# A decoder layer with routed experts: groups of 14 and 14 tiles, seven pieces begun in the front, ranks ahead of the residual addition, and the last quad stored by tiles

## The diff under test

The groups are cut at tile 14 instead of 16. This gives 15 and 15 pieces instead of 16 and 14. Six pieces instead of four are front pieces, and a seventh is begun in the front's last step; the first two use the bank `pXQ` for both transpose and product and are copied by ScalarE in step 7. In each step the ranks on TensorE, and `pick`, `row_all` and `ridx` on VectorE, come ahead of the second residual addition. The count and tables of both groups are made inside the front, as soon as the group's last quad is ranked. GpSimd waits for normalized rows by tile. The last routed quad is gathered, added and stored tile by tile. The diff, cut to its core:

```diff
-GROUP_QUADS = [range(4), range(4, ROUTED)]
-GROUP_TILES = [range(quads[0] * TQ, (quads[-1] + 1) * TQ) for quads in GROUP_QUADS]
+GROUP_TILES = [range(14), range(14, ROUTED * TQ)]
+GROUP_END = [(ts[-1] // TQ) for ts in GROUP_TILES]
...
-FRONT_PIECES = 4
+EARLY = 2
+FRONT_PIECES = EARLY + 4
...
         def by_vector(n):
-            return n < FRONT_PIECES or n % 2 == 0
+            return EARLY <= n < FRONT_PIECES or n >= FRONT_PIECES and n % 2 == 0
...
         def t_bank(n):
-            return [pXQ, pCK][n % 2] if n < FRONT_PIECES else [pXQ, pCK, pS, pO][n % 4]
+            if n < EARLY:
+                return pXQ
+            m = n - EARLY
+            return [pXQ, pCK][m % 2] if m < 4 else [pXQ, pCK, pS, pO][m % 4]
...
# SyncE: the last stores
-            sp.wait_ge(res_out, 16 * NQ)
+            for j in range(TQ):
+                t = (ROUTED - 1) * TQ + j
+                sp.wait_ge(last_done, j + 1)
+                sp.dma_start(out[:, t, :], xres[:, t, :]).then_inc(res_out, 16)
+            sp.wait_ge(res_out, 16 * (NQ - 1 + TQ))
...
# GpSimd: scatters, then gathers
-                pool.wait_ge(xn_done, q + 1)
...
+                    if t % TQ == 0:
+                        pool.wait_ge(ridx_done, q + 1)
+                    pool.wait_ge(xn_done, t + 1)
...
+            for j in range(TQ):
+                t = (ROUTED - 1) * TQ + j
                 for k in range(TOPK):
...
+                    pool.indirect_dma_start(yg[:, t, k, :], None, yrows[1],
+                                            bass.IndirectOffsetOnAxis(ap=yidx[:, t, k:k + 1], axis=0)
+                                            ).then_inc(yg_last[j][k], 16)
...
# ScalarE, in the order of a step
+                if i == NQ:
+                    put(1)
...
+                if i == NQ - 1:
+                    act_copy(0)
...
+                if i == NQ - 1:
+                    put(0)
                 if norm_round(i + 1):
                     norm_root(i + 1)
...
+                if i == NQ - 1:
+                    act_copy(1)
+                if i == NQ:
+                    put(4)
...
# VectorE, in the order of a step
-                if d == GROUP_QUADS[1][0]:
-                    counts(0)
-                if d == GROUP_QUADS[1][0] + 1:
-                    table_to_sbuf(0)
                 if a is not None:
                     add_proj_bias(a)
-                    last = norm_stats(a, 0)
...
                 if i == NQ:
-                    dve_copy(1)
+                    dve_copy(2)
+                if d is not None and d < ROUTED:
+
+                    dve.wait_ge(rank_ps, d + 1)
+                    dve.tensor_tensor(pick[:, :, :, :], hot[:, tiles(d), :, :],
...
+                    dve.tensor_copy(ridx[:, tiles(d), :], row_all[:, tiles(d), :]).then_inc(ridx_done, 1)
+                if i == NQ:
+                    dve_copy(3)
                 if b is not None:
 
                     dve.wait_ge(pv_ps, b + 1)
...
                 if i == NQ:
-                    dve_copy(2)
-                if d is not None and d < ROUTED:
-
-                    dve.wait_ge(rank_ps, d + 1)
...
+                    dve_copy(4)
+                if d == GROUP_END[0]:
+                    counts(0)
+                if d == GROUP_END[1]:
+                    counts(1)
+                if a is not None:
+                    last = norm_stats(a, 0)
...
# VectorE, the end
-            for e in range(14, E):
+            for e in range(12, 22):
                 dense(e)
-            for q in range(4, ROUTED):
-                combine(q)
+            combine(4)
+            for e in range(22, E):
+                dense(e)
+            combine(5)
+            for j in range(TQ):
...
+                    dve.scalar_tensor_tensor(xres[:, t, :], yg[:, t, k, :], gate[:, t, k:k + 1], xres[:, t, :],
+                                             ALU.mult, ALU.add).then_inc(last_done if k else last_half_done, 1)
...
# TensorE, in the order of a step
                 if i == NQ:
-                    pe.wait_ge(wex_in, 16)
-
-                    pe.wait_ge(kT_done, NQ)
-                    pe.wait_ge(v_done, NQ)
-                    chunks_T(0)
-                    chunks_T(1)
+                    products(1)
...
+                if d is not None and d < ROUTED:
+                    ranks(d)
                 if i == NQ:
-                    products(0)
+                    pe.wait_ge(kT_done, NQ)
+                    chunks_T(2)
+                    chunks_T(3)
...
+                if i == NQ - 1:
+                    chunks_T(0)
                 if i == NQ:
-                    pe.wait_ge(probT_done, NQ)
-                    chunks_T(2)
-                    products(1)
+                    products(2)
+                    chunks_T(4)
+                    products(3)
...
-                    products(3)
-                    for n in range(4, 4 + AHEAD):
+                    products(5)
+                    for n in range(FRONT_PIECES, FRONT_PIECES + AHEAD):
                         chunks_T(n)
-                    products(4)
-                if d is not None and d < ROUTED:
...
+                    products(6)
...
+                if i == NQ - 1:
+                    pe.wait_ge(wex_in, 16)
+                    products(0)
+                    chunks_T(1)
...
-            for n in range(5, GROUP_START[1]):
+            for n in range(FRONT_PIECES + 1, GROUP_START[1]):
```

More of the change, by code:

```diff
@@ L281, in decoder_layer @@
         half_done, res_done = sem("half_done"), sem("res_done")
+        last_half_done, last_done = sem("last_half_done"), sem("last_done")
+        yg_last = [[sem(f"yg_last{j}_{k}") for k in range(TOPK)] for j in range(TQ)]
         xn_last_ps, xn_last_done, w_two_done, w_last_done = (
@@ L344, in by_vector @@
         def by_vector(n):
-            return n < FRONT_PIECES or n % 2 == 0
+            return EARLY <= n < FRONT_PIECES or n >= FRONT_PIECES and n % 2 == 0
         def wait_copied(eng, n):
[L349 to L352, removed]
+            if by_vector(n):
+                eng.wait_ge(xcT_dve_done, sum(by_vector(m) for m in range(n + 1)))
             else:
-                eng.wait_ge(xcT_act_done, (n - FRONT_PIECES) // 2 + 1)
+                eng.wait_ge(xcT_act_done, sum(not by_vector(m) for m in range(n + 1)))
         def t_bank(n):
-            return [pXQ, pCK][n % 2] if n < FRONT_PIECES else [pXQ, pCK, pS, pO][n % 4]
+            if n < EARLY:
+                return pXQ
+            m = n - EARLY
+            return [pXQ, pCK][m % 2] if m < 4 else [pXQ, pCK, pS, pO][m % 4]
         def y_bank(n):
-            return [pV, pPT][n % 2] if n < FRONT_PIECES else [pV, pPT, pN][n % 3]
+            if n < EARLY:
+                return pXQ
+            m = n - EARLY
+            return [pV, pPT][m % 2] if m < 4 else [pV, pPT, pN][m % 3]
         def load_of(loads, q):
@@ L425, in _ @@
                     load(n)
-            for q in [*range(4), NQ - 1, *range(4, ROUTED)]:
+            for q in [*range(4), NQ - 1, *range(4, ROUTED - 1)]:
                 if q < ROUTED:
@@ L533, in act_copy @@
                 act.wait_ge(xcT_ps, n + 1)
-                act.wait_ge(y_ps, n - 3)
+                wait(act, y_ps, n - 3)
                 act.activation(xcT[n % 4][:, :], t_bank(n)[:, :], ACT.Copy).then_inc(xcT_act_done, 1)
@@ L552, in _ @@
                     act.activation(probT[:, :], pPT[:, :], ACT.Copy).then_inc(probT_done, 1)
-                if i == NQ:
-                    put(0)
-                    put(1)
                 if i == NQ + 1:
-                    put(3)
-                    act_copy(5)
+                    put(5)
+                    act_copy(7)
                 if d is not None:
@@ L562, in _ @@
                         t = d * TQ + j
-                        last = act.activation(xn[:, t, :], xres[:, t, :], ACT.Identity,
-                                              bias=nmr[:, j:j + 1], scale=rstd[:, 1, i * TQ + j:i * TQ + j + 1])
-                    last.then_inc(xn_done, 1)
+                        act.activation(xn[:, t, :], xres[:, t, :], ACT.Identity, bias=nmr[:, j:j + 1],
+                                       scale=rstd[:, 1, i * TQ + j:i * TQ + j + 1]).then_inc(xn_done, 1)
+                if i == NQ:
+                    put(2)
+                    put(3)
                 if i == NQ + 1:
-                    put(4)
+                    put(6)
                 if p is not None:
@@ L582, in _ @@
                     act.activation(xnT[:, :], pN[:, :], ACT.Copy).then_inc(xnT_done, 1)
+                if b is not None:
+                    act.wait_ge(logit_ps, b + 1)
+                    act.activation(logit[:, tiles(b), :], lg_ps, ACT.Copy).then_inc(logit_done, 1)
                 if p is not None:
@@ L811, in dve_copy @@
                 dve.wait_ge(xcT_ps, n + 1)
-                if n >= 4:
-                    dve.wait_ge(y_ps, n - 3)
+                wait(dve, y_ps, n - 3)
```

(124 more changed lines are left out.)

113 lines of the change are left out of this document (57 added, 56 removed).

## What the kernel has to compute

```python
x = x + proj_b                                  # what the first attention amounts to here
h = layernorm(x)
q, k, v = h @ Wq.T + bq, ctx @ Wk.T + bk, ctx @ Wv.T + bv
x = x + softmax(q @ k.T / sqrt(128)) @ v        # 64 queries by 64 keys per sequence
h = layernorm(x)
w = softmax(h @ router_w.T)                     # 32 experts
vals, idx = top_k(w, 2)
x = x + sum(vals[k] * (h @ expert_weights[idx[k]]) for k in range(2))
```

## Where the time went without the edit

| what | value |
|---|---|
| time, median of 3 runs | 201.14 us (200.17 to 201.46) |
| time of the profiled execution | 201.01 us |
| its span in the trace | 199.2 us |
| TensorE busy | 143.8 us (72%) |
| VectorE busy | 146.6 us (74%) |
| ScalarE busy | 103.6 us (52%) |
| GpSimd busy | 114.0 us (57%) |

### Its profile

The page is one execution under the profiler, slowest core; times in us unless marked ns, Lnnn a source line. Parts: engine busy times, 40 slices in busy tenths (PEclk is TensorE's granted clock), DMA queues, the critical chain, the costliest instruction groups (busy, mean ns, idle before and its releaser), DMA issues.

```text
span 199.2 us, 4127 instructions
## 1 busy us (share of the span) xinstructions
PE 143.8 (72%) x1218; PEld 125.5 (63%) x1218; DVE 146.6 (74%) x648; ACT 103.6 (52%) x260; POOL 114.0 (57%) x134
## 2 busy tenths in 40 slices
PE   0796897968778489959899499681897986990000
PEld 0475675656657278859899399581897976990000
DVE  0987999999999958856458669208559999999720
ACT  2376888797878365364766425534244562562000
POOL 7000007777777777777710038777777777787710
PEclk9999999999999957996999969999599996998555
DMA  5699999941111138789778989986543323222520
GB/s 176 175 292 368 378 405 381 393 185 56 53 53 58 54 129 230 238 245 306 250 276 267 309 256 259 348 288 212 161 155 84 81 53 92 56 53 92 163 76 0
DMA packets 25062, 38.37 MB, mean 193 GB/s; under 512 B 3888, under 2 KB 11344, under 8 KB 25040
## 3 DMA queue, kind: packets, MB, share of 16 engines
q1 hardware_dynamic: 16800, 22.55, 34.8%
q0 software_dynamic: 3584, 7.35, 12.4%
q10 hardware_dynamic: 4656, 8.21, 11.2%
HBM read 20.27 MB, written 17.83 MB: 191 GB/s over the span
## 4 chain that ended last, share of the span: by engine, by line
DVE 27%; PE 22%; POOL 16%; issue 10%; SPq 8%; DMA 6%; ACT 6%; POOLq 1%; ACTq 1%; DVEq 0%
POOL yg L486 16%; SPq L419 5%; DVE stats L743 4%; PE pPT L1038 4%; DVE xres L905 3%; DMA xc<-xrows 3%; PE pN L1038 2%; DMA pack_a<-in_pack_a 2%; PE pV L1038 2%; DVE idx L853 2%; PE pO L1076 2%; DVE xres L736 2%; DVE xres L805 2%; DVE mv L750 1%; PE pXQ L995 1%
## 5 line engine op out<-in xcount | busy, mean ns | idle before, releaser
L475 POOL DMA_INDIRECT xrows<-xn,ridx x56 | 54.3, 969 | 41.9 <-DVE ridx L922 26.4
L486 POOL DMA_INDIRECT yg<-yrows,yidx x56 | 55.9, 999 | 33.1 <-issue 16.8
L1038 PE MATMUL pPT<-W_all,xcT 128*128 (+1 forms) x88 | 14.4, 316 | 5.8 <-DVE xcT L814 4.8
L805 DVE SCALAR_TENSOR_TENSOR xres<-yg,gate,xres 128x128 f32<-128x128 f32 x56 | 15.7, 345 | 3.7 <-DMA yg<-yrows,yidx 3.1
L1038 PEld LDWEIGHTS pPT<-W_all,xcT 128*128 128x128 f32 x88 | 13.0, 227 | 6.6 <-DVE xcT L814 5.0
L563 ACT ACTIVATE xn<-xres,nmr,rstd 128x128 f32<-128x128 f32 x32 | 13.2, 482 | 1.9 <-DVE nmr L884 1.5
L743 DVE BATCH_NORM_STATS2 stats<-xres 128x6 f32<-128x128 f32 x64 | 13.9, 279 | 0.3
L526 ACT ACTIVATE yc<-pPT 128x512 f32<-128x512 f32 x11 | 6.5, 593 | 14.1 <-PE pPT L1038 13.7
L794 DVE TENSOR_TENSOR xres<-xres,scaled_y 128x512 f32<-128x512 f32 x16 | 11.1, 693 | 2.3 <-ACT scaled_y L599 1.0
L1076 PE MATMUL pO<-v,probT 128*128 128x129 f32 x48 | 8.2, 310 | 4.8 <-ACT probT L552 4.8
L1038 PE MATMUL pV<-W_all,xcT 128*128 128x128 f32 (+1 forms) x80 | 10.7, 277 | 0.0
(11 more groups left out here) (182 smaller groups left out, 384.5 us busy)
## 6 DMA issues: line engine op xcount, KB each, us to landing
yrows<-yc ACTq DMA_DIRECT2D x30, 256.0 KB, 4.0
xrows<-zeros SPq DMA_DIRECT2D x2, 2048.0 KB, 20.0
xc<-xrows SPq DMA_DIRECT2D x16, 256.0 KB, 3.9
xc<-xrows SPq DMA_DIRECT2D x56, 64.0 KB
out<-xres SPq DMA_DIRECT2D x8, 256.0 KB, 2.1
xrows<-xn,ridx POOLq DMA_INDIRECT x56
yg<-yrows,yidx POOLq DMA_INDIRECT x56, 2.6
ctxT<-in_ctx_T SPq DMA_DIRECT2D x3, 256.0 KB, 3.9
```

The source lines that it names most:

```text
L475: pool.indirect_dma_start(xrows[g], bass.IndirectOffsetOnAxis(ap=ridx[:, t, k:k + 1], axis=0), xn[:, t, :], None).then_inc(scat[g], 16)
L486: pool.indirect_dma_start(yg[:, t, k, :], None, yrows[g], bass.IndirectOffsetOnAxis(ap=yidx[:, t, k:k + 1], axis=0)).then_inc(yg_in[q][k], 16)
L805: last = dve.scalar_tensor_tensor(xres[:, t, :], yg[:, t, k, :], gate[:, t, k:k + 1], xres[:, t, :], ALU.mult, ALU.add)
L1038: last = pe.matmul(y_bank(n)[:, j * D:(j + 1) * D], xcT[n % 4][:, j * P:(j + 1) * P], W_all[:, ds(cols[j], D)], start=True, stop=True)
```

## Timing with the edit

Run time went up by 2.5%.

| | before | changed |
|---|---|---|
| time, median | 201.30 us (200.17 to 202.41, 4 runs) | 206.18 us (205.79 to 207.30, 4 runs) |
| ratio, 95% interval | | 1.0251 (1.0181 to 1.0322) |
| time of the profiled execution | 201.01 us | 206.36 us |
| its span | 199.2 us | 204.6 us |
| first gather starts | 117.09 us | 122.28 us |

The account below looks back on a forecast made before the run. GpSimd's queue of 56 gathers was taken to set the end, its length unchanged. From 201.1 us, 2.5 for an earlier gather start and 1.5 for the tail gave about 197.1; predicted 197.0 us, range 193.8 to 200.3 us.

Parts of the forecast that it names:

- The bound: GpSimd's queue of 56 gathers sets the end: 71.8 us, not shortened; time moves with its start and tail.
- The pieces behind the front: Behind the front, eight pieces left instead of eleven, one every 1.33 us: 4.0 us saved.
- The step that failed: Inside the front: two more pieces and a serial ScalarE chain give back 1 to 3 us; gathers net 2.5 us sooner.
- the ranks ahead: In the front, ranks before the residual addition: earlier scatters against a wait close behind the one-hot sums, counted zero.
- The strongest way to the other side: In the front, VectorE stalls 0.5 us in six steps, chain costs 3 us or more: gathers 2 us later, about 202 us.
- The two early pieces: Inside the front: about 2.2 us of TensorE work plus a serial chain through ScalarE and one bank, costing 1 to 3 us.
- The tail: After the last gather: three additions fewer (0.85 us) and a quarter of the store (0.6 us) save 1.5 us.

Follow-up runs that it names:

- the reordered kernel: Changed kernel with the early pieces' copies and products reordered, piece 1's behind the last quad's exponentials, transposes and ranks: 204.56 us, 1.0196 (1.0114 to 1.0278).

## Afterwards

### Why the prediction was wrong

It forecast 197.0 us, 2% faster; the changed kernel took 206.18 us, 2.5% slower.

**The bound was right.** The prediction said that the time goes with the start of GpSimd's 56 gathers. They took 71.9 us from first to last start, 71.8 before, with no stall between the groups, and from the first gather to the end of the span it was 82.3 us against 82.1. The first gather started 5.2 us later, and the span is 5.4 us longer. (The pace was given as 1.28 us; 56 starts have 55 gaps, so 71.8 us make 1.30 us each.)

**The pieces behind the front were right in kind.** The prediction took 4.0 us off for three pieces fewer behind the front; from the last routing round to the first gather the trace shows 3.5 us less. But two of the three had only moved into the front. With nothing kept of the change but the groups of 14, group 0's tables a step earlier, the waits by tile and the tail by tiles, the kernel took 199.70 us, a ratio of 0.9956 (0.9921 to 0.9990).

**The step that failed is what happens inside the front.** The prediction gave back 1 to 3 us there and counted zero for the ranks ahead; 4.0 less 1 to 3 us is 1 to 3 us, of which it took 2.5. The front was 8.7 us longer up to the last routing round, 7.4 us of it in one step, the one that begins with the last quad's exponentials (18.6 us instead of 11.2). There its value products (exponentials times values) start 8.8 us after the score differences, 3.0 us before the change. The cause is new work and new waits put ahead of the last quad's attention and of its routing in the queues of the engines. With the order of that step put back as it was before, and the rest of the change kept, the kernel took 199.70 us instead of 206.18. The parts, put back on top of this kernel alone or together:

- *Ranks ahead of the residual addition, priced at zero.* Put alone on the kernel of 199.70 us they made 203.42 us (1.0183, 1.0081 to 1.0285): 3.7 us by the medians, the largest single part. In that step TensorE waits for VectorE's one-hot sums from 82.0 to 83.5 us, while the rows of piece 0, group 0's first, are ready at 81.5 us and the transposed exponentials at 82.5 us, and the value products start 2.2 us later. The strongest way to the other side had named a stall of VectorE of 0.5 us in each step; it was TensorE that waited for the sums, 0.3 to 0.7 us in the earlier steps, which took no longer for it (26.0 us for three of them, 26.1 without), and 1.5 us in this one.
- *The values in two halves, not priced at all.* The change also makes each quad's values (the context times Wv) in two halves, the second behind the router's products, which neither the prediction nor the diff above shows. Alone on the same kernel: 201.96 us (1.0081, 1.0038 to 1.0123), 2.3 us by the medians. The values are ready later, and ScalarE begins the last quad's exponentials only behind them, 1.0 us after the start of the differences instead of 0.5. Three steady steps of the front, those of the routing of quads 0 to 2, take 27.4 us with the halves alone, 26.0 with the ranks alone and 26.1 with neither, so the small loss there is theirs, and not that of the ranks. With both the halves and the ranks, 203.87 us (1.0172, 1.0119 to 1.0224): hardly more than the ranks alone.
- *Group 1's count and tables inside the front, not priced.* With them on top of both, 206.42 us (1.0283, 1.0220 to 1.0347), 2.5 us more by the medians; the intervals just touch. In the changed kernel VectorE waits 1.8 us for the count, and the last routing round starts 2.9 us after its logits.
- *The two early pieces, priced at 1 to 3 us against 2.7 of the 4.0 us.* (The prediction had 2.2 us of TensorE work for them; its own rows, 0.49 and 0.89 us a piece, make 2.8.) With them, which is the full change, 206.18 us: no difference. They lengthen the step by another 3.6 us, and what follows is 2.2 us shorter; in the two traces the steps ahead of it happen to differ by 2.1 us the other way. Only ordering their copies and products behind the last quad's exponentials brought the first gather 2.4 us forward in the trace (204.56 us, 1.0196, 1.0114 to 1.0278, an interval that overlaps that of the full change).

So the main cause is the order of work in the front, above all inside that step: putting it back as it was gave back the 6.5 us between 206.18 and 199.70. The ranks ahead are its largest part when put alone, 3.7 us. In the changed kernel itself that wait doesn't show: the one-hot sums are done at 84.6 us, and TensorE, held by the early pieces, comes to the ranks at 86.9 us. So undoing the ranks alone gave nothing clear of noise: the changed kernel took 205.91 us with them put back (1.0288, 1.0199 to 1.0378), and the value products still started 6.5 us after the differences. Not settled is how the loss of the full change divides; the parts overlap, and their sum by single prices (3.7, 2.3, 2.5 and 0 us) is more than 6.5 us.

**The tail was wrong too.** The prediction took 1.5 us off for three additions (0.85 us) and a smaller last store (0.6 us, an estimate with no row behind it; from issue to landing it was 1.5 us instead of 2.0). The last store did land 4.5 us instead of 5.7 us after the last gather's start (198.7 - 194.2 and 194.5 - 188.8), 1.2 us sooner, and nothing came of it: from the last gather to the end it was 10.38 us, 10.36 before, and 10.37 to 10.44 in the eight other kernels. The end isn't set by the stores. The kernel before has these lines for the end of the program:

```profile
L85 POOLq DRAIN  x1: 25067/25067/25067, 173.9 to 173.9; - x1
...
L85 SPq DRAIN  x1: 13/13/13, 194.7 to 194.7; - x1
```

and the changed one:

```profile
L85 POOLq DRAIN  x1: 25118/25118/25118, 179.3 to 179.3; - x1
...
L85 SPq DRAIN  x1: 13/13/13, 198.9 to 198.9; - x1
```

A DRAIN row has its duration in ns three times (least, median, most of one) and then its start in us. GpSimd's begins some 15 us ahead of the last gather's start, in the row of its queue, and lasts 25.1 us. SyncE, which waits for the stores, is done at 194.7 and 198.9 us, while GpSimd's drain ends at 199.0 and 204.4 us, just ahead of the end of the span. The prediction had summed the chain that ends with the last store, which had 4 to 6 us of slack against that drain.

By the Trainium skill's page "Trainium Architecture — The Big Picture" (Inside one NeuronCore), each engine has its own instruction stream and meets the others only at semaphores. The traces agree: with only the ranks ahead put on the kernel of 199.70 us, TensorE stood still for 1.51 us at one wait, with piece 0, whose rows were ready, behind it in its stream.

### What to carry to other kernels

Before moving work ahead in an in-order queue, ask what stands behind it there and when its input comes in the slowest step, not in the steady one: moving the ranks ahead put a wait of 1.5 us in front of the last quad's products and cost 3.7 us, where one piece fewer behind the front saves 1.3. When a change has several parts and undoing each alone gives nothing, undo them cumulatively and then put single parts back on the good kernel; shared waits hide each other otherwise. Look at which engine's own end closes the span before pricing a shorter tail.

### What the runs showed of the hardware

- After the start of the last of 56 indirect gathers GpSimd's closing DRAIN went on for 10.1 to 10.2 us (188.84 to 199.0, 194.22 to 204.4), though the gathered rows were used 2.5 to 2.6 us after it. The end of the span followed, at 10.36 to 10.44 us in all ten kernels. What GpSimd does in that time the traces don't show.
- The last store of the changed kernel, one tile (64 KB), landed 1.5 us after its issue, and that of the kernel before, four tiles (256 KB), 2.0 us after it. The medians over all such stores are 2.0 us (4 of one tile) and 2.1 us (8 of four tiles in the kernel before), so a quarter of the bytes saved little.
- After TensorE had been idle for 0.8 and then 1.4 us in the step that begins with the last quad's exponentials, the eight matmuls of piece 1 took 2.07 us, against 1.15 us for the same piece in the reordered kernel, where the mean granted clock of 80 to 90 us is 1.00 instead of 0.83. By the Trainium skill's page "TensorE: Matmul & The Clock Gate" (What's actually happening), the clock is either 1.2 or 2.4 GHz and the lower one is that of an idle engine; the traces agree in direction: one duration is 1.8 times the other.
